# Operand tiles of TensorE placed on multiples of 512 bytes in an attention and LoRA kernel

## The edit

Tiles that PE reads (a, vf, xt, zt, v, p) are allocated on multiples of 512 bytes in their partition, and a row of v_hi takes 288 words instead of 258, of which the matmuls still read 258. Nothing is added to or taken from the instructions. Addresses before, in bytes of the partition, modulo 512: a_hi, a_lo, vf_hi and vf_lo 32; xt and zt 0; v_hi 0 and 64 (two buffers); v_lo 128; p_hi and p_lo 448. The helper `sb` of before gives no alignment.

```diff
--- before.py
+++ after.py
@@ -52,6 +52,8 @@
     ORDER = (4, 5, 6, 7, 2, 3, 0, 1)
     PAIRS = TILES // 2
     ONES = 2
+    LINE = 512
+    V_ROW = D + 32
     BLOCK = 32
     QUADS = PT // BLOCK
     RANK, DDIM = lora_down.shape
@@ -83,6 +85,10 @@
     with ctx:
         def sb(name, shape, dt=f32):
             return ctx.enter_context(nc.sbuf_tensor(name, shape, dt))
+
+        def operand(name, shape):
+
+            return ctx.enter_context(nc.sbuf_tensor(name, shape, f32r, align_bytes=LINE))
 
         def bank(name):
             return ctx.enter_context(nc.psum_tensor(name, [PT, BANK], f32))
@@ -100,10 +106,10 @@
         minus_half = sb("minus_half", [PT, TILES])
         minus_one = sb("minus_one", [PT, TILES])
         eps_all = sb("eps_all", [PT, TILES])
-        a_hi = sb("a_hi", [PT, DT, D], f32r)
-        a_lo = sb("a_lo", [PT, DT, D], f32r)
-        vf_hi = sb("vf_hi", [PT, DT, 2 * D], f32r)
-        vf_lo = sb("vf_lo", [PT, DT, 2 * D], f32r)
+        a_hi = operand("a_hi", [PT, DT, D])
+        a_lo = operand("a_lo", [PT, DT, D])
+        vf_hi = operand("vf_hi", [PT, DT, 2 * D])
+        vf_lo = operand("vf_lo", [PT, DT, 2 * D])
         e_row = sb("e_row", [PT, D])[:, :]
         b_parts = sb("b_parts", [PT, DT + 1])
         z_bias = b_parts[:, 0:DT]
@@ -129,12 +135,12 @@
         e_shift = sb("e_shift", [PT, TILES])
         e_raw = sb("e_raw", [PT, TILES])
         e = [sb(f"e{i}", [PT, TILES]) for i in range(2)]
-        xt_hi = [sb(f"xt_hi{i}", [PT, DT, S], f32r) for i in range(2)]
-        xt_lo = [sb(f"xt_lo{i}", [PT, DT, S], f32r) for i in range(2)]
-        zt_hi = sb("zt_hi", [PT, DT, S], f32r)
-        zt_lo = sb("zt_lo", [PT, DT, S], f32r)
-        v_hi = [sb(f"v_hi{i}", [PT, TILES, D + ONES], f32r) for i in range(2)]
-        v_lo = [sb(f"v_lo{i}", [PT, TILES, D], f32r) for i in range(2)]
+        xt_hi = [operand(f"xt_hi{i}", [PT, DT, S]) for i in range(2)]
+        xt_lo = [operand(f"xt_lo{i}", [PT, DT, S]) for i in range(2)]
+        zt_hi = operand("zt_hi", [PT, DT, S])
+        zt_lo = operand("zt_lo", [PT, DT, S])
+        v_hi = [operand(f"v_hi{i}", [PT, TILES, V_ROW]) for i in range(2)]
+        v_lo = [operand(f"v_lo{i}", [PT, TILES, D]) for i in range(2)]
 
 
         tile_max = sb("tile_max", [PT, Q])
@@ -144,8 +150,8 @@
         max_col = sb("max_col", [PT, Q // BLOCK])
         s = sb("s", [PT, TILES, Q])
         raw = sb("raw", [PT, RAW, Q])
-        p_hi_sb = sb("p_hi", [PT, TILES, Q], f32r)
-        p_lo_sb = sb("p_lo", [PT, TILES, Q], f32r)
+        p_hi_sb = operand("p_hi", [PT, TILES, Q])
+        p_lo_sb = operand("p_lo", [PT, TILES, Q])
         p_sum_inv = sb("p_sum_inv", [PT, 2])
 
 
@@ -1069,9 +1075,9 @@
                     n = ORDER[2 * j + m]
                     first, last = (j, m) == (0, 0), (j, m) == (PAIRS - 1, 1)
                     hi, lo = p_pair(g, p_hi_sb, j)[:, m, q], p_pair(g, p_lo_sb, j)[:, m, q]
-                    nc.tensor.matmul(o[:, 0:D + ONES], hi, v_hi[i][:, n, :], start=first, stop=False)
+                    nc.tensor.matmul(o[:, 0:D + ONES], hi, v_hi[i][:, n, 0:D + ONES], start=first, stop=False)
                     nc.tensor.matmul(o[:, 0:D], hi, v_lo[i][:, n, :], start=False, stop=False)
-                    mm = nc.tensor.matmul(o[:, 0:D + ONES], lo, v_hi[i][:, n, :], start=False, stop=last)
+                    mm = nc.tensor.matmul(o[:, 0:D + ONES], lo, v_hi[i][:, n, 0:D + ONES], start=False, stop=last)
                 return mm
 
             def p_times_v(g, u):
```

## The program it belongs to

```python
def attn(x, wq, bq, wk, bk, wv, bv):
    q = x @ wq.T + bq
    k = x @ wk.T + bk
    v = x @ wv.T + bv
    scores = jnp.einsum('bqd,bkd->bqk', q, k) * x.shape[-1] ** (-0.5)
    return jnp.einsum('bqk,bkd->bqd', softmax(scores), v)

def ffn(h, W, b, lora_down, lora_up, down_aux, up_aux):
    w2 = up_aux @ (lora_up @ (lora_down @ down_aux))
    return h @ W.T + b + h @ w2.T

xn = layernorm(x)             # x: (8, 1024, 256) float32
out = x + attn(xn, ...) + ffn(xn, ...)
```

## The kernel as it stood

| what | value |
|---|---|
| median of 3 runs | 520.66 us (520.42 to 521.0) |
| span of the profiled execution | 518.8 us |
| PE busy | 509.2 us, 98%, 2948 matmuls |
| PE weight loads busy | 447.3 us, 86% |
| DVE busy | 367.3 us, 71% |
| ACT busy | 276.6 us, 53% |
| POOL busy | 372.0 us, 72% |
| granted TensorE clock, mean | 0.999 |
| matmuls of P times V, 128x258 or 128x256 | 1536, 281 to 283 ns each |
| matmuls with vf streaming, 128x512 | 384, 394 to 396 ns each in their large groups |

### Profiler output for the unedited kernel

The page is one execution under the profiler, slowest core; times in us unless marked ns, Lnnn a source line. Parts: engine busy times, 40 slices in busy tenths (PEclk is TensorE's granted clock), DMA queues, the critical chain, the costliest instruction groups (busy, mean ns, idle before and its releaser), DMA issues.

```text
span 518.8 us, 8100 instructions
## 1 busy us (share of the span) xinstructions
PE 509.2 (98%) x2948; PEld 447.3 (86%) x2948; DVE 367.3 (71%) x839; ACT 276.6 (53%) x589; POOL 372.0 (72%) x221
## 2 busy tenths in 40 slices
PE   5999999999999999999999999999999999999997
PEld 5677897989889898898988889898988989889897
DVE  4789866967589584885868767696758758376594
ACT  3746667364744747267381655736474462725450
POOL 2834785986789866998669879698678976671730
PEclk9999999999999999999999999999999999999999
DMA  8020014000040003200050100501002010000002
GB/s 248 28 82 0 1 38 167 1 40 2 30 174 1 40 1 100 104 2 40 1 202 2 42 2 0 203 1 42 0 29 95 1 42 1 40 1 2 40 1 81
DMA packets 8694, 25.04 MB, mean 48 GB/s; under 512 B 1850, under 2 KB 3792, under 8 KB 7760
## 3 DMA queue, kind: packets, MB, share of 16 engines
q1 hardware_dynamic: 7328, 24.38, 12.9%
q10 hardware_dynamic: 1328, 0.16, 0.2%
HBM read 16.15 MB, written 8.39 MB: 47 GB/s over the span
## 4 chain that ended last, share of the span: by engine, by line
PE 94%; DVE 1%; ACT 1%; issue 0%; DVEq 0%
PE o_ps L1072 12%; PE o_ps L1074 11%; PE o_ps L1073 11%; PE g_ps L992 11%; PE g_ps L994 10%; PE g_ps L993 10%; PE s_ps L992 8%; PE s_ps L993 8%; PE s_ps L994 8%; PE o_ps L992 1%; PE o_ps L994 1%; PE o_ps L993 1%; ACT prod L601 1%; PE s_ps L1072 0%; PE s_ps L1074 0%
## 5 line engine op out<-in xcount | busy, mean ns | idle before, releaser
L501 POOL TENSOR_TENSOR p_lo<-s,p_hi 128x1024 fp32r<-128x1024 f32 x60 | 142.8, 2408 | 41.6 <-ACT p_hi L651 41.6
L644 ACT ACTIVATE s<-s,e 128x512 f32<-128x512 f32 x128 | 84.3, 714 | 117.1 <-DVE s L842 117.0
L1072 PE MATMUL o_ps<-v_hi,p_hi 128*128 128x258 f32 x480 | 136.0, 283 | 0.0
L1074 PE MATMUL o_ps<-v_hi,p_lo 128*128 128x258 f32 x480 | 135.6, 283 | 0.0
L1073 PE MATMUL o_ps<-v_lo,p_hi 128*128 128x256 f32 x480 | 135.0, 281 | 0.0
L1073 PEld LDWEIGHTS o_ps<-v_lo,p_hi 128*128 128x128 f32 x480 | 91.1, 190 | 1.8
L1072 PEld LDWEIGHTS o_ps<-v_hi,p_hi 128*128 128x128 f32 x480 | 90.3, 188 | 1.8
L1074 PEld LDWEIGHTS o_ps<-v_hi,p_lo 128*128 128x128 f32 x480 | 90.6, 189 | 0.0
L801 DVE SCALAR_TENSOR_TENSOR tile_max<-s_ps,e,tile_max 128x512 f32<-128x512 f32 x80 | 59.9, 749 | 33.0 <-PE s_ps L994 30.9
L992 PE MATMUL s_ps<-xt_hi,zt_hi 128*128 128x512 f32 x192 | 75.2, 392 | 0.0
L994 PE MATMUL s_ps<-xt_hi,zt_lo 128*128 128x512 f32 x192 | 74.8, 390 | 0.0
(11 more groups left out here) (157 smaller groups left out, 990.5 us busy)
## 6 DMA issues: line engine op xcount, KB each, us to landing
out<-base SPq DMA_DIRECT2D x15, 512.0 KB, 2.6
x_sb<-in_L_attn_x SPq DMA_DIRECT2D x7, 1024.0 KB, 8.4
x_t<-in_x_t SPq DMA_DIRECT2D x6, 1024.0 KB, 6.4
x_sb<-in_L_attn_x SPq DMA_DIRECT2D x4, 256.0 KB, 6.6
out<-base SPq DMA_DIRECT2D x4, 128.0 KB, 1.9
s<-in_L_attn_wk SPq DMA_DIRECT2D x1, 256.0 KB, 3.2
s<-in_L_attn_wq SPq DMA_DIRECT2D x1, 256.0 KB, 6.1
s<-in_L_attn_wv SPq DMA_DIRECT2D x1, 256.0 KB, 6.9
```

Of the source, the lines that this page charges most:

```text
L501: nc.gpsimd.tensor_tensor(p_pair(g, p_lo_sb, j), s_pair(j), p_pair(g, p_hi_sb, j).bitcast(f32), ALU.subtract).then_inc(p_lo_made, 1)
L644: nc.scalar.activation(s[:, n, :], s[:, n, :], ACT.Exp, bias=e[b % 2][:, n:n + 1]).then_inc(p_made, 1)
L1072: nc.tensor.matmul(o[:, 0:D + ONES], hi, v_hi[i][:, n, :], start=first, stop=False)
L1074: mm = nc.tensor.matmul(o[:, 0:D + ONES], lo, v_hi[i][:, n, :], start=False, stop=last)
```

## On the chip

The kernel needs nearly the same time, 0.39% less.

| what | before | after |
|---|---|---|
| median time | 520.81 us (5 runs) | 518.61 us (5 runs, 518.57 to 518.90) |
| ratio after / before | | 0.9961, 95% interval 0.9950 to 0.9971 |
| span of the profiled execution | 518.8 us | 516.8 us |

The kernel is 0.39% faster, about 2.2 us. First the chain by engine in the profile after, which answers to the earlier trace rows: PE bounds the kernel as before.

The account below looks back on a forecast made before the run. The prediction took PE's matmul pace as the bound: 3.9 us plus 0.8 us made 4.7 us off 520.66 us, discounted a little for the rival. It forecast 516.6 us, between 509.5 and 521.3, with chance 0.55 of faster.

Parts of the forecast that it names:

- P times V, put at nothing: The 1536 matmuls of P times V, 119 ns each: no gain added, though 3 ns each would be 4.6 us.
- the gain in the 512-wide matmuls, put at 4.7 us: Matmuls with a or vf, 3.9 us, plus slow matmuls right after such batches, 0.8 us: together 4.7 us saved.
- PE's pace as the only thing that counts: PE bounds the kernel wherever the change acts, ending the chain last for 94% of the span.
- the rival, that ACT and DVE slow these groups: In the a and vf groups, ACT and DVE work sets the slow pace; time stays 520.6 us; within 0.2%: chance 0.34.
- The slow steps behind a vf group: The first six or so matmuls after a batch also run slow, perhaps 120 in all, 0.8 us to gain.
- 7 ns off each of 576 matmuls: 192 matmuls with a and 384 with vf each lose about 7 ns to placement: 3.9 us to gain.
- 2 ns a matmul as the risk: Each of the 1536 matmuls of P times V gets 2 ns slower, giving 523.7 us; chance of slower 0.11.
- The same for all rows: P times V runs at 119 ns a matmul for all eight rows of v_hi, whatever their drift.
- collisions with the writes of POOL and ACT: Tiles of p and v that now start alike collide with POOL's and ACT's writes into them, slowing P times V 2 ns each.
- a tile off the multiples of 64 bytes is slow by itself: Tiles a and vf, 32 bytes past a multiple of 64, cost about 7 ns a matmul.

## Afterwards

### Why the prediction was right in its direction and about twice too large

The prediction was 516.6 us, 4.1 us less than before; measured were 518.6 us, 2.2 us less. Two terms of its sum failed: P times V, put at nothing, got 1.5 us slower, and the gain in the 512-wide matmuls, put at 4.7 us, was 3.5 us.

**The cause of the measured time.** PE, 98% busy, goes from matmul to matmul with hardly a wait, so the time is nearly the sum of its start-to-start distances. The new places of the tiles a and vf took 3.5 us out of that sum, and the new places of p and v together put 1.5 us back in. The first was isolated by putting a and vf alone back at 32 bytes past a multiple of 512: the kernel took 522.1 us instead of 518.6. The second was isolated twice: with p alone back at its old place the kernel took 516.4 us, with the rows of v_hi alone back at 258 words 517.7 us.

**What held.** The prediction read from the timeline that 512-wide matmuls whose two tiles lie 32 bytes apart modulo 64 start every 232 to 234 ns and the others every 226, put this down to placement, and took PE's pace as the only thing that counts. It gave a discount for the rival, that ACT and DVE slow these groups. That rival is out: putting the four tiles back, with all else as after, brought back 232.6 and 233.7 ns and with them the time. The slow steps behind a vf group, which it had put down to the same cause, are gone as well: the first matmul of the scores behind a vf group took 237.8 ns on average and takes 226.7 ns now.

**What was mis-sized.** The prediction took 7 ns off each of 576 matmuls, 3.9 us, and 0.8 us for the slow steps behind the groups: 4.7 us. Measured were 4.9 ns for the 192 with a (0.94 us), 5.6 ns for the 384 with vf (2.11 us) and 0.44 us in the scores: 3.5 us. The pace of 226 to 227 ns is reached inside a batch, but not at its edges: from the first matmul of a vf group behind P times V to the next it was 231.7 ns before and is 237.4 ns now. And the 48 matmuls with vf of the first batch, between which PE waits, hardly gained: 235.5 ns before, 233.8 ns now.

**What was missed.** The prediction added nothing for P times V, since its pace before was the same 119 ns for all rows of v_hi, and named 2 ns a matmul as the risk that would turn the result, 523.7 us. That figure leaves out the gain: with its 4.7 us even 2 ns more would have been 519.0 us, still faster than before. The pace of P times V rose by 0.95 ns a matmul, from 119.65 to 120.60, 1536 times: 1.46 us, about 30% of the 4.7 us. "The same for all rows" does not hold in nanoseconds of the trace: the rows of before differed, from 117.6 to 122.4 ns on average over the batches that use the first of the two buffers of v_hi. Placement was at work there already: row 5 took 122.4 ns in these batches and 119.7 ns in the others, whose buffer lay 64 bytes further on modulo 512; after the change, with both buffers at 0, it took 120.5 ns in both. So placement could go either way. The risk it gave was of the right kind, p and v starting alike, but the reason it gave, collisions with the writes of POOL and ACT, does not explain the loss: the matmuls of P times V during which both POOL and ACT were idle (379 before, 369 after) went from 119.7 to 121.1 ns, and those during which p was being written from 120.3 to 119.3 ns.

**What was wrong in the rule.** The prediction held that a tile off the multiples of 64 bytes is slow by itself. It is not:

| place of a and vf | place of xt and zt | with a, ns | with vf, ns |
|---|---|---|---|
| 32 (before) | 0 | 232.9 | 233.7 |
| 64 | 0 | 233.2 | 230.5 |
| 256 | 0 | 227.8 | 228.1 |
| 0 (after) | 0 | 228.0 | 228.1 |
| 64 | 64 | 228.8 | 228.8 |

With a and vf on multiples of 64 and the rest as before, the kernel took 520.0 us and won only 0.8 us; with all four kinds of tiles at 64 it took 518.8 us. What counts, by these rows, is how the weights and the stream of PE lie to each other: 0 or 256 bytes apart modulo 512 is fast, 32 and 64 bytes apart is slow. One comparison is looser than the rest: the two rows for 64 differ also in the places of v, p and the tiles behind vf, as a and vf at 64 with all else as after was not run. Whether 128 apart is fast was not tried for the 512-wide matmuls.

These pairs are PE's own two reads, the stream of one matmul and the weights for the next, which overlap in time (by the profile a weight load takes 188 ns, in a step of 227). The Trainium skill, page "SBUF — State Buffer", section "Who interferes with whom", describes PE's two read ports as independent and says that "PE and ACT never wait on anyone". By that the change would have given no difference, 520.8 us. The traces differ: with nothing but a and vf (and two small tiles behind them) put at other addresses, the pace moved by about 5 ns a matmul, so here the measurement decides. That the two reads meet in some part of the memory is my reading of the table; no run shows the mechanism.

**What stays open.** For streams of 512 columns, tiles on multiples of 512 are among the fast ones. For the streams of 256 and 258 columns in P times V the same places, with rows of v_hi every 1152 bytes, were the slowest of those run (120.6 ns); with p at 448 it took 119.2 ns, with rows every 1032 bytes 119.4 ns. The order of fast and slow rows is not set by the places of p and v alone either: with a, vf, xt and zt all at 64, and p and v modulo 512 where the change put them, row 2 of v_hi took 120.1 and row 0 122.9 ns, against 122.8 and 121.1 after. The runs show the sizes, but not why the sign turns.

### What to carry to other kernels

Where PE goes from matmul to matmul without waits, compare the start-to-start distance of each kind of matmul, in nanoseconds and by weights and stream; kinds with equal columns and unequal distances point at the places of the tiles. Place the weights and the stream of a 512-wide matmul 0 or 256 bytes apart modulo 512, and change the place of one pair at a time: here everything aligned but p gave 516.4 us, where everything aligned gave 518.6 us. A few ns are worth it only through the count, 5 ns times 576 against 1 ns times 1536.

### What the runs showed of the hardware that was not expected

- Well-placed 512-wide matmuls of this kernel start every 226.7 ns, with hardly any spread (496 of 768 distances in the scores after are 227 ns and 250 are 226 ns), at a granted clock of 1.0, that is 2.4 GHz. No placement that was run made them faster.
- The Trainium skill, page "TensorE: Matmul & The Clock Gate", section "Back-to-back issue gap", gives N / 2.4 + 2.5 ns at the warm clock for the gap of isolated matmuls, 215.8 ns for 512 columns. This trace shows 226.7 ns, 10.9 ns more, with new 4-byte weights for each matmul.
- Badly placed pairs also slow what comes behind them. Before, the first seven matmuls of the scores behind a vf batch averaged 231.4 ns although their own tiles were well placed, and they took 226.7 ns once vf lay on a multiple of 512.
- POOL's product that writes p_lo goes with the place of p: 2408 ns before, 2439 after, and 2415 with p alone put back. In all kernels run it took 2408 to 2415 ns with p at 448 and 2425 to 2441 ns with p at 0.
